# Second attention begins with the first token set, the second set is finished inside its first batches

### Which function is being tuned?

```python
# layer 0 attention: differential cross attention, 16 heads of 8+8, x += attention(norm(x), norm(ctx))
attn = softmax(s1) - lam * softmax(s2); out = rms_norm(attn @ v) @ W_o
# layer 0 feed-forward: 9 experts, each token goes to the best 2
scores = sigmoid(xn @ gate.T + bias); top_scores, selected = top_k(scores, 2)
out = sum over its 2 experts of share * (silu(xn @ w1.T) * (xn @ w3.T)) @ w2.T
# layer 1 attention: 16 heads of 64; queries from norm(x), keys and values from norm(ctx) and norm(x), 512 rows
out = softmax(q @ k.T) @ v @ Wout
# layer 1 feed-forward: 8 experts, each token goes to one, 256 places per expert
```

### Which lines change?

- `over_batches` takes how many batches are written out at the start and at the end: 1 and 2 for the first attention, 3 and 1 for the second. `is_batch(b, n)` is true in a written-out batch `n`.
- Set 0 is routed in batch 6 of the first attention. Its scatters: four in batch 6, six in batch 7, three and three in the drain, none behind.
- Set 1 is routed in iterations 2 to 10 of the block loop, before in 3 to 12.
- Adds and both norms of set 0 stand in iterations 34 to 49 of the block loop, in new tiles `xln` in the space of `late`.
- The second attention starts when the two groups of set 0 are turned and copied. `kvh` and `kvl` move to space that the raw weights don't use.
- Gathers of set 1: one per half in batch 0. Its adds and norms on DVE, squares on ACT and roots on POOL stand in the halves of batches 0 and 1. PE turns its two groups in batch 2 by way of `KB`, and ACT copies them from there.

```diff
-        kvh, kvl = (keys1[:, 2 * INNER + k * KV:2 * INNER + (k + 1) * KV] for k in range(2))
+        kvh, kvl = (keys1[:, 3 * INNER + k * KV:3 * INNER + (k + 1) * KV] for k in range(2))
+        xln = [late[:, (0, 512, 4096, 4608)[g]:(0, 512, 4096, 4608)[g] + 512].rearrange("p (t d) -> p t d", d=D) for g in range(4)]
-        def over_batches(eng, step, own=None, per_turn=0):
-            step(0, True, False, True)
-            with eng.Fori(1, B - 1) as b:
+        def over_batches(eng, step, first=1, last=1, own=None, per_turn=0):
+            for b in range(first):
+                step(b, True, b > 0, True)
+            with eng.Fori(first, B - last) as b:
...
# POOL, first attention
-                    if new and not more and h in (9, 10, 11, 13):
+                    if is_batch(b, B - 2) and h in (9, 11, 13, 15):
                         if h == 9:
                             pool.wait_ge(zeroed2, 16 * GROUPS)
-                        scatter(0, {9: 0, 10: 1, 11: 2, 13: 3}[h], 1)
+                        scatter(0, (h - 9) // 2, 1)
+                    if is_batch(b, B - 1) and h in (4, 5, 9, 10, 11, 13):
+                        scatter(0, 4 + (4, 5, 9, 10, 11, 13).index(h), 1)
                     if not new and h in (3, 8):
-                        scatter(0, {3: 4, 8: 7}[h], 3)
-            scatter(0, 10, 2 * SET - 10)
+                        scatter(0, {3: 10, 8: 13}[h], 3)
             scatter(1, 0, 2 * SET)
-            gather(0)
-            gather(1)
-            inverse_roots(8, 8)
+            gather(0, 0, 2 * SET)
+            inverse_roots(8, 4)
# POOL, second attention
+                        if is_batch(b, 0):
+                            gather(1, TB * p + t, 1)
+                        if is_batch(b, 0) and (p, t) == (7, 1):
+                            inverse_roots(12, 1)
...
# DVE, block loop
-                if 34 <= i < 42:
-                    combine2((i - 34) // 4, (i - 34) % 4 // 2, (i - 34) % 2 * 2, 2)
-            normalise(8, [(x[:, g, :], x_tok[:, g, :]) for g in four] + [(x_tok[:, g, :], x_tok[:, g, :]) for g in four], combine_late)
+                if i in (34, 35, 37, 38):
+                    combine2((i - 34) // 3, (i - 34) % 3)
+                if i in (36, 39, 42, 45):
+                    centre(8 + (i - 36) // 3)
+                if i in (39, 42, 45, 48):
+                    deviate(8 + (i - 39) // 3)
+                if i in (41, 44, 47, 49):
+                    rescale(8 + (i - 40) // 3)
# DVE, second attention
+                        if is_batch(b, 0):
+                            if t == 1 and p in (4, 5):
+                                combine2(2, p - 4)
+                            if (p, t) == (6, 1):
+                                centre(12)
+                            if (p, t) == (7, 1):
+                                deviate(12)
+                        if is_batch(b, 1):
+                            if t == 1 and p in (0, 1):
+                                combine2(3, p)
+                            if (p, t) == (1, 0):
+                                rescale(12)
+                            if t == 1 and p in (2, 4, 5):
+                                centre({2: 13, 4: 14, 5: 15}[p])
+                            if (p, t) in ((3, 1), (6, 0), (6, 1)):
+                                deviate({(3, 1): 13, (6, 0): 14, (6, 1): 15}[p, t])
+                            if (p, t) in ((5, 0), (7, 0), (7, 1)):
+                                rescale({(5, 0): 13, (7, 0): 14, (7, 1): 15}[p, t])
# ACT, behind the weights' high parts
+            for g in range(2):
+                copy_rows(g, banks[g][:, :])
+            act.wait_ge(c_copied, 2)
             kv_highs(0)
# PE
-                    if i == 9:
+                    if i == 7:
                         rank(1)
+            for g in range(2):
+                turn_rows(g, banks[g])
+                            if is_batch(b, 2) and p in (1, 2):
+                                pe.wait_ge(c_copied, 2 + p)
                             make_keys(N + 1, (p + 1) % PAIRS)
+                        if is_batch(b, 2) and t == 1 and p in (0, 1):
+                            pe.wait_ge(k1_ready, N + 2)
+                            turn_rows(2 + p, KB)
```

More of the change, by code:

```diff
@@ L361, in build, with is_batch @@
         block = ctx.enter_context(nc.Block())
-        def over_batches(eng, step, own=None, per_turn=0):
-            step(0, True, False, True)
-            with eng.Fori(1, B - 1) as b:
+        def over_batches(eng, step, first=1, last=1, own=None, per_turn=0):
+            for b in range(first):
+                step(b, True, b > 0, True)
+            with eng.Fori(first, B - last) as b:
                 if own:
-                    own.loop(b, 1, per_turn)
+                    own.loop(b, first, per_turn)
                 step(b, True, True, True)
             if own:
-                own.end_loop(B - 2)
-            step(B - 1, True, True, False)
+                own.end_loop(B - last - first)
+            for b in range(B - last, B):
+                step(b, True, True, b < B - 1)
             step(B, False, True, False)
+        def is_batch(b, n):
+            return isinstance(b, int) and b == n
         def lagged(b, u, lag, new, old, units):
@@ L850, in step @@
                         number_blocks()
-                    if new and not more:
-                        if h == 1:
-                            add_bias(0)
+                    if is_batch(b, B - 2):
                         if h == 2:
@@ L1138, in step @@
                         act.activation(xmT[:, bass.ds((b - 1) * S, S)], FIN[:, 0:S], ACT.Copy).then_inc(next_copied, 1)
-                    if new and not more and h == 1:
+                    if is_batch(b, B - 2) and h == 1:
                         squash(0)
-            over_batches(act, step)
+            over_batches(act, step, 1, 2)
             def copy_x(g):
@@ L1366, in step @@
                         at_least(pe, next_copied, b)
+                        if is_batch(b, B - 2):
+                            pe.wait_ge(gate_biased, 1)
                         project(b + 1, 0)
-                    if new and not more and h == 0:
+                    if is_batch(b, B - 2) and h == 0:
                         pe.wait_ge(small_in, 112)
```

132 lines of the change are left out of this document (81 added, 51 removed).

### Where does the old version spend its time?

The page is one execution under the profiler, slowest core; times in us unless marked ns, Lnnn a source line. Parts: engine busy times, 40 slices in busy tenths (PEclk is TensorE's granted clock), DMA queues, the critical chain, the costliest instruction groups (busy, mean ns, idle before and its releaser), DMA issues.

```text
span 1266.7 us, 24946 instructions
## 1 busy us (share of the span) xinstructions
PE 1019.5 (80%) x7368; PEld 709.3 (56%) x7368; DVE 815.8 (64%) x2554; ACT 643.4 (51%) x1490; POOL 521.9 (41%) x786
## 2 busy tenths in 40 slices
PE   2484999999996499941699999999999999983090
PEld 1252666666664377730466666666666666653080
DVE  2673999999996163537677777777777777756011
ACT  0352777777774143422566666666666666651020
POOL 3332667676768322434233333333333333322405
PEclk9577999999998699975799999999999999995595
DMA  5259565565550215210000000000000000004212
GB/s 158 82 139 316 152 180 168 147 178 168 150 162 26 68 41 160 62 44 12 1 1 1 1 1 0 0 0 0 0 0 0 0 0 1 1 1 132 63 34 63
DMA packets 88233, 85.93 MB, mean 68 GB/s; under 512 B 9266, under 2 KB 79542, under 8 KB 87664
## 3 DMA queue, kind: packets, MB, share of 16 engines
q1 hardware_dynamic: 84352, 77.64, 20.8%
q0 software_dynamic: 3824, 7.58, 2.0%
HBM read 56.00 MB, written 12.58 MB: 54 GB/s over the span
## 4 chain that ended last, share of the span: by engine, by line
PE 63%; DVE 11%; POOL 7%; issue 6%; SPq 4%; DMA 3%; ACT 3%; POOLq 0%; DVEq 0%; ACTq 0%
PE bank L1270 11%; PE bank L1514 9%; PE bank L1565 8%; PE turned L1270 6%; PE bank L1481 5%; DVE late L826 3%; PE bank L1304 3%; PE bank L1482 3%; PE bank L1483 3%; PE bank L1342 2%; PE bank L1574 2%; PE bank L1468 2%; POOL xs_scratch L521 2%; PE bank L1442 2%; PE bank L1443 2%
## 5 line engine op out<-in xcount | busy, mean ns | idle before, releaser
L598 POOL TENSOR_SCALAR work<-work,small 128x512 f32<-128x512 f32 x256 | 174.6, 696 | 358.4 <-DVE small L957 358.4
L1270 PE MATMUL bank<-const,work 128*128 128x128 f32 (+1 forms) x1248 | 179.4, 285 | 102.3 <-DVE work L646 68.5
L1270 PEld LDWEIGHTS bank<-const,work 128*128 128x128 f32 (+1 forms) x1248 | 149.7, 146 | 131.3 <-DVE work L646 66.1
L980 DVE TENSOR_REDUCE small<-bank 128x1 f32<-128x512 f32 x256 | 164.7, 685 | 88.0 <-PE bank L1514 88.0
L1220 ACT ACTIVATE work<-bank,small 128x512 f32<-128x512 f32 x256 | 174.7, 687 | 82.1 <-DVE small L980 82.0
L826 DVE CUSTOM_DVE_ANT_0 late<-bank,work 128x256 f32<-128x256 f32 x512 | 186.0, 418 | 35.0 <-DMA work<-in_mask 19.7
L542 POOL TENSOR_SCALAR late<-late,small 128x256 f32<-128x256 f32 x256 | 121.9, 488 | 105.9 <-DVE small L826 104.7
L1270 PE MATMUL turned<-const,late 128*128 128x128 f32 x1024 | 144.6, 283 | 8.4 <-ACT late L1122 7.0
L1122 ACT ACTIVATE late<-turned 128x512 f32<-128x512 f32 x256 | 138.4, 591 | 23.8 <-PE turned L1270 22.0
L1514 PE MATMUL bank<-keys,high 64*128 64x512 f32 x768 | 124.0, 428 | 6.3 <-ACT work L1220 5.5
L1270 PEld LDWEIGHTS turned<-const,late 128*128 128x128 f32 x1024 | 111.5, 143 | 30.1 <-issue 6.9
(11 more groups left out here) (217 smaller groups left out, 1692.7 us busy)
## 6 DMA issues: line engine op xcount, KB each, us to landing
work<-in_mask SPq DMA_DIRECT2D x128, 256.0 KB, 3.6
qk<-high SPq DMA_DIRECT2D x128, 64.0 KB, 2.1
qk<-planes SPq DMA_DIRECT2D x128, 64.0 KB, 2.1
xs_scratch<-zeros SPq DMA_DIRECT2D x12, 256.0 KB, 3.2
late<-xs_scratch SPq DMA_DIRECT2D x12, 256.0 KB, 4.6
ys_scratch<-work SPq DMA_DIRECT2D x12, 256.0 KB, 2.3
ffnw<-in_W SPq DMA_DIRECT2D x2, 1024.0 KB, 7.1
ffnw<-in_W SPq DMA_DIRECT2D x8, 256.0 KB, 6.9
```

The source lines that it names most:

```text
L598: pool.tensor_scalar(P1[:, n, t, :], P1[:, n, t, :], rc1[:, n, t:t + 1], 1.0, ALU.mult, ALU.mult).then_inc(p1_ready, 1)
L980: dve.tensor_reduce(nm1[:, 2 * (p % 2) + r, t:t + 1], SA[r][:, :], X, ALU.max, negate=True).then_inc(nm1_ready, 1)
L1270: return pe.transpose(dst, src, ident)
```

### What were the times without the change?

| | |
|---|---|
| median of 3 runs | 1271.01 us (1268.25 to 1274.95) |
| profiled execution, its time | 1268.45 us |
| its span, first to last instruction | 1266.7 us |
| mean granted TensorE clock | 0.898 |
| PE busy | 1019.5 us, 80% |
| DVE, ACT, POOL busy | 815.8, 643.4, 521.9 us |

### What did the forecast say?

PE was taken to set the pace, with two holes around the feed-forward to shrink. Terms −11.0 + 0.5 + 2.0 − 46.5 + 1.3 + 1.5 = −52.2 gave 1216.2 us (1218.8 by the median); forecast 1217, range 1209 to 1228.

### What happened to the run time?

Change in run time: -4.0%.

The changed kernel takes 1219.27 us (median of 4 runs, 1218.72 to 1224.08), the kernel before beside it 1270.92 us (4 runs, 1268.25 to 1274.95). The ratio is 0.960, with an interval from 0.956 to 0.964: 51.7 us less. The profiled execution took 1219.08 us, with a span of 1217.0, 49.7 us under that of before.

The account below looks back on a forecast made before the run.

Parts of the forecast that it names:

- Scatters: Before the feed-forward: with no scatter after the drain, the first set's load is issued earlier, −11.0 us.
- Routing a batch sooner: First attention: set 0's routing surcharge of 3.6 us moves from batch 7 to 6, the sum stays; +0.5 us.
- Border of the sets: Feed-forward, between sets: earlier scatters leave set 1's load behind block 19's copy in SP's queue, so 0 us gained.
- Pieces in the block loop: First set's adds and norms in blocks 34 to 49: blocks 39, 42 and 45 stall PE, +2.0 us.
- Second hole: Between the last block and the second attention: PE starts at 559.8 instead of 606.25, −46.5 us.
- Gathers: Second attention, batch 0: 16 gathers on POOL, one per half step, 1.25 us each, fit its slack; cost 0.
- rival 2: Second attention: gathers hold up POOL's multiplications, +16 us, giving 1233; chance 0.04.
- Second set's pieces: Second attention: 17.5 us of adds and norms on DVE mostly fit its idle time, +1.3 us.
- Rival 1: Added DVE pieces are on the path, in the second attention and blocks 39 to 45: 1231 us; chance 0.11.
- Rival 4: Second attention: batches 0 to 2 written out need fresh instructions, slower than before, 1277 us or more; chance 0.01.
- PE's transposes in batch 2: Second attention: two groups of four transposes and two waits for a copy, +1.5 us.
- Clock at the start of the second attention: Low clock expected to remain there, not in the sum; some 2 to 3 us gained if it stays away.

Follow-up runs that it names:

- e6: Changed kernel with the first set's gate scores from an exponential instead of a sigmoid, and set 1's load behind group 3's store: 1213.57 us, ratio 0.955.
- e2: Changed kernel with the first attention as before: set 0 routed in batch 7, six scatters behind the drain: 1227.33 us, ratio 0.967.
- e4: Changed kernel with the second set's first load one place earlier in SP's queue, behind the store of group 3: 1215.26 us, ratio 0.958.
- e1: The changed kernel run again, unaltered, as yardstick: 1222.26 us, ratio 0.964.
- e7: Changed kernel with the second set's adds and norms in the second attention cut to a small part: 1220.86 us, ratio 0.962.
- e8: Changed kernel with the first set's adds and norms in the block loop cut to a small part: 1219.00 us, ratio 0.959.
- e10: e9 with the variances of the first set's norms one block later (40, 43, 46): 1213.81 us, ratio 0.956.
- e3: Kernel before with only the first attention's part of the change: set 0 routed in batch 6, no scatter behind the drain: 1262.50 us, ratio 0.995.
- e11: e10 with the second set's pieces spread over batches 0 to 2 and PE's transposes in pairs 5 and 6 of batch 2: 1209.82 us, ratio 0.954.
- e9: e6 run again with the same code, as base for later runs: 1214.05 us, ratio 0.957.

### Why the prediction held, step by step

It said 1217 with a range of 1209 to 1228; 1219.27 was measured. Two steps carried it, and both were read from a wait's two ends. Two small terms were mis-sized, the routing and the second set's pieces, and the border lost time to a load that landed late.

*Scatters*, −11.0 predicted: the wait behind the drain fell by 11.1. The drain's last scatter still set it: its start plus 2.30 us is the load's issue in both kernels.

*Routing a batch sooner*, +0.5 predicted, +2.3 measured: mis-sized. The prediction let the surcharge move and took it that "the sum stays"; what it left out is that the clock can fall there. Batch 7 was forecast under 38.5 and took 37.30, so the routing's price in batch 7 of before was not 3.6 but 42.07 − 37.30 = 4.8 us. In batch 6, beside a projection, that price is 5.1 (some 43 us were forecast for the batch) without a drop of the clock (43.56 in e6) and 7.1 with it (45.53). The sum of both batches is 80.83 in e6, 0.3 over before; the other 2.0 are the clock (1.6) and the table loads (0.4), which batch 7 of before had too. Without the drop the move would have cost 0.7, near the 0.5 of the sum. The clock had not been thought of there at all, as it stood at 1.00 in both batches of the earlier trace rows. In e2 it fell in batch 7 too, with the code of before, and the batch took 1.0 more; the kernel before had no drop there in its one profiled execution.

*Border of the sets*, 0 predicted: right in its mechanism, shown by e4. The wait itself was 4.34 us instead of 2.72, as the load landed 4.8 us after its issue instead of 3.1; in the other kernels that keep the load's place it was 2.6 to 4.0 (2.88 in e1, the same code). In the changed kernel's profile a drop of the clock followed, as in the kernel before, in e1's it did not. In e7 it followed a wait of 2.64. What makes the landing vary was not looked into.

*Pieces in the block loop*, +2.0 predicted, 1.8 measured (24.89 against 23.12 us), in the blocks named, and e8 and e10 each take it away.

*Second hole*, −46.5 predicted, −46.7 measured. In its working ACT was the last; in the trace ACT and DVE end within 0.3 us of each other.

*Gathers*, 0 predicted: the 16 in the second attention took 1.00 to 1.06 us where the earlier trace rows has 0.94, and no wait of PE stands behind one. In four half steps POOL's next multiplication starts right behind the gather and 0.23 to 0.32 us after the inverse that it needs, where 0.09 is usual (618.25 + 0.16 to 618.50), so it is late by about the 0.2 that the prediction counted. The prediction's and the earlier trace rows did not show every case, though. In the kernel before, one gather of 32 took 1.24 us. It was issued while DVE ran a subtraction on 512 elements with both operands in SBUF; in e3 the gather at the same place took 1.24 too:

```profile
571.45 0.69 DVE L635 TENSOR_TENSOR work<-x,small 128x512 f32<-128x512 f32 x1
571.72 1.24 POOL L529 DMA_INDIRECT late<-ys_scratch,place_i  x1 [0.30 <-issue]
```

In the second attention of the changed kernel no gather was issued beside such a subtraction: in pair 6 the centring ends at 618.32 and the gather stands behind the multiplications, at 620.02. So rival 2 cost nothing here. A kernel with a gather beside a centring in the second attention was not run. The Trainium skill (SBUF — State Buffer, section SBUF: two separate sides) has POOL's descriptors wait while DVE runs an operation that takes the shared port pair; the two gathers of 1.24 us agree with that. The gather at 567.98 in the kernel before, issued while DVE's adds ran, took 0.95, so the adds, whose operands lie in SBUF as well, did not hold it.

*Second set's pieces*, +1.3 predicted, 2.9 measured: 1.5 in pair 6 of batch 0 and 1.4 in batch 1 (1.7 against e11), there in pairs 5 and 6. The stretch came out 2.5 us over 65.1, where one to two at most were forecast. The cause is in the rows of pair 6 above. The prediction set the pieces against the idle time before the next maximum. What they really delay is the inverse of the sums, which stands behind them in DVE's queue and ahead of POOL's multiplications, and in pair 6 part of the idle time is spent waiting for ACT's split. Rival 1 was right in kind there and wrong in size. Rival 4 has nothing behind it: written-out batches without pieces take 64.57 us (e11).

*PE's transposes in batch 2*, +1.5 predicted, 1.1 measured (1.3 against e11).

*Clock at the start of the second attention.* A low clock there was expected to stay and to be worth 2 to 3 us if it did not. It stayed: over the first 4 us behind the first keys the granted clock of the changed kernel is 0.50. A second drop behind it came in 10 of 14 profiled executions and cost 1.6 us in e10 and 2.7 in e6.

*The sum* of 1216.2 met a profiled 1219.08, 2.9 us more: routing +1.8, drain −0.4, block loop with its border +2.5, second attention up to the end of the next stretch −0.4 (the pieces' +1.6, against the drop that stayed away and the cheaper transposes), unchanged code +1.5 at the start and −0.4 and −1.7 at the end, and some tenths in what is left. A part of its closeness is luck: errors of 1 to 3 us of both signs stood against each other.

### What carries over to other kernels?

A wait that two conditions end together goes only when both are moved; price the removal of one at nothing and look in each issuing queue for the other. When work is put into an engine's idle time, ask what stands next in that engine's queue and who waits for that, not how long the idle time is; a place where the engine is itself waiting for another has less room than its idle time says. Terms of 1 to 2 us can be paid or lost by one drop of the clock, so they are read from intervals between like instructions, not from the time of the run.

### What did the runs show of the hardware?

- The granted clock fell to 0.54 and 0.60 in two stretches of 2 us while PE was busy in all of both: in batch 6, right behind the 16 gate matmuls (128x9 each, 1.95 us for all in e3). It came in 11 of 12 profiled executions with the routing in batch 6 (not in e6), in one of two with the routing in batch 7 (e2), and cost 1.6 us in the one and 1.0 in the other batch. What releases it is not shown: the kernel before has the same 16 matmuls in 1.95 us and no drop behind them.
- The same code can have a drop of the clock in one execution and not in the next: behind the first keys e6 has it and e9 doesn't, and the stretch to the first add takes 104.35 and 101.68 us.
- The six loads of the second set's rows landed 3.3 us after their issue in one execution of the changed kernel (e1) and 4.8 in another.
- A gather issued on POOL while DVE subtracted with both operands in SBUF took 1.24 us (in two traces), one issued while DVE's scaled adds ran 0.95.
